# Two small attentions on one Trainium2 core: the value rows of the second half are made later, in other PSUM banks

## The edit

In both attentions TensorE makes the second half's value rows after the second weighing, and not ahead of the second half's scores. Their PSUM banks are 2 and 3 instead of 6 and 7; the first half's scores have been read from there by then (`scaled` 4). The scores of the second half now wait for keys and queries alone. On VectorE the two copies of these values out of PSUM move from ahead of the sums of group 3 to behind `up_to_exponent(4)`, that is, ahead of `up_to_exponent(5)`. The amount of work is the same.

```diff
+        VALUE_BANK = (4, 5, 2, 3)
...
-                            mm = nc.tensor.matmul(ps[:, 4 + g // 2, (g % 2) * D:(g % 2 + 1) * D],
+                            mm = nc.tensor.matmul(ps[:, VALUE_BANK[g // 2], (g % 2) * D:(g % 2 + 1) * D],
...
                 self.wait(pe, "k_kept_late", 4)
-                value_rows(1)
                 self.wait(pe, "q_kept", 4)
-                self.wait(pe, "v_kept", 8)
                 scores(1)
                 self.wait(pe, "scaled", 4)
-                for g in range(4):
-                    weigh(g)
+                weigh(0)
+                weigh(1)
+                value_rows(1)
+                weigh(2)
+                weigh(3)
+                self.wait(pe, "v_kept", 8)
                 weigh(4)
...
-                    v = ps[:, 4 + i, :].rearrange("p (g h a d) -> p g h a d", g=2, h=8, a=2)
+                    v = ps[:, VALUE_BANK[i], :].rearrange("p (g h a d) -> p g h a d", g=2, h=8, a=2)
...
                     if g == 4:
-                        keep_values(2)
-                        keep_values(3)
                         sums(3)
                         turn(2)
                         up_to_exponent(4)
+                        keep_values(2)
+                        keep_values(3)
                         continue
```

## The program it belongs to

```python
# first attention (with biases), on a per-sequence mix of x, layer-normalised
Q, K, V = split_heads(Xn @ Wq + bq), split_heads(Xn @ Wk + bk), split_heads(Xn @ Wv + bv)
scores = einsum('bhqd,bhkd->bhqk', Q, K) / sqrt(16)
A = softmax(where(causal, scores, -inf), axis=-1)
x = x + einsum('bhqk,bhkd->bhqd', A, V) @ Wo + bo
x = x + ffn(lora_ffn(x))
# second attention (no biases, q scaled by beta), its output feeds a linear attention
q, k, v = proj(h, Wq), proj(h, Wk), proj(h, Wv)
attn = softmax(causal(einsum(q * beta, k) / sqrt(16)), axis=-1)
out = einsum('bhqk,bhkd->bhqd', attn, v) @ Wo.T
...
```

## Baseline

| what | value |
|---|---|
| device time, median of 3 runs (lowest to highest) | 630.63 us (628.39 to 634.52) |
| the profiled execution's own time, and its span | 630.28 us, 628.5 us |
| busy share of the span: PE, DVE, ACT, POOL | 81%, 58%, 38%, 41% |
| the first attention | from 26.23 us (first key projection) to 84.52 us (last output projection) |
| the second attention | from 265.70 us to 320.40 us |
| first attention, granted TensorE clock from 41.00 to 44.00 us, during the late key projection that began at 41.12 us | 0.50 |
| the same from 44.00 to 53.00 us | 1.00 |

### Profiler output for the unedited kernel

The page is one execution under the profiler, slowest core; times in us unless marked ns, Lnnn a source line. Parts: engine busy times, 40 slices in busy tenths (PEclk is TensorE's granted clock), DMA queues, the critical chain, the costliest instruction groups (busy, mean ns, idle before and its releaser), DMA issues.

```text
span 628.5 us, 10567 instructions
## 1 busy us (share of the span) xinstructions
PE 508.0 (81%) x4069; PEld 372.6 (59%) x4069; DVE 364.0 (58%) x784; ACT 235.9 (38%) x510; POOL 258.7 (41%) x240
## 2 busy tenths in 40 slices
PE   2968799999998999998785399377899795089966
PEld 1546458886886888766432136355677493088856
DVE  2746667886786767547646247954658456133321
ACT  6124854442433433325920013363546341034430
POOL 5024635463442222145747700577641104635550
PEclk9978699999999999998697559857969976589997
DMA  4990053000000000010019929210000001298215
GB/s 159 407 397 13 3 158 104 1 1 1 0 1 0 1 1 2 0 53 2 1 49 244 234 79 365 71 41 18 22 17 1 3 1 44 95 342 277 99 56 198
DMA packets 25953, 55.95 MB, mean 89 GB/s; under 512 B 4728, under 2 KB 17169, under 8 KB 25008
## 3 DMA queue, kind: packets, MB, share of 16 engines
q1 hardware_dynamic: 19936, 45.06, 21.3%
q0 software_dynamic: 5968, 10.22, 5.8%
HBM read 44.24 MB, written 12.37 MB: 90 GB/s over the span
## 4 chain that ended last, share of the span: by engine, by line
PE 27%; issue 10%; DVE 6%; DMA 4%; SPq 2%; POOL 2%; ACT 1%; another core or an unknown queue 0%; DVEq 0%; ACTq 0%
PE ps L1322 4%; PE ps L1117 2%; PE ps L1319 2%; PE ps L1734 2%; PE ps L1332 2%; DMA work<-in_wE_dram 1%; PE ps L403 1%; DMA wmid<-in_wE_dram 1%; DVE work L1270 1%; PE ps L1107 1%; PE ps L1381 1%; PE ps L1093 1%; PE ps L1127 1%; POOL sorted L1790 1%; SPq L1903 1%
## 5 line engine op out<-in xcount | busy, mean ns | idle before, releaser
L691 PE MATMUL ps<-x_split,gate_up_split 128*128 128x512 f32 x408 | 102.1, 393 | 0.1
L691 PEld LDWEIGHTS ps<-x_split,gate_up_split 128*128 128x128 f32 x408 | 76.5, 188 | 18.3 <-issue 1.7
L884 POOL TENSOR_TENSOR gate_up_split<-wbig,gate_up_split 128x768 fp32r<-128x768 f32 (+1 forms) x25 | 42.7, 1710 | 71.5 <-ACT gate_up_split L824 71.5
L1920 POOL DMA_INDIRECT work<-new_kv,prepi x40 | 43.2, 1079 | 48.8 <-DMA new_kv<-work 37.7
L715 PE MATMUL ps<-hidden_split,down_split 128*128 128x512 f32 x168 | 46.4, 406 | 7.5 <-ACT hidden_split L873 6.0
L890 POOL TENSOR_TENSOR down_split<-wbig,down_split 128x384 fp32r<-128x384 f32 (+1 forms) x25 | 29.9, 1195 | 50.3 <-ACT down_split L831 50.2
L806 DVE TENSOR_TENSOR hidden_split<-work,hidden_split 128x512 fp32r<-128x512 f32 x34 | 31.1, 915 | 23.1 <-ACT hidden_split L873 23.1
L1793 POOL DMA_INDIRECT chosen<-work x31 | 30.5, 984 | 32.9 <-ACT work L1779 18.3
L715 PEld LDWEIGHTS ps<-hidden_split,down_split 128*128 128x128 f32 x168 | 32.3, 194 | 15.9 <-issue 8.8
L873 ACT ACTIVATE hidden_split<-work 128x512 fp32r<-128x512 f32 x34 | 21.4, 630 | 53.7 <-DVE work L801 53.7
L595 POOL TENSOR_TENSOR work<-work,prep 128x512 f32<-128x512 f32 x16 | 16.8, 1047 | 53.6 <-DVE prep L481 52.9
(11 more groups left out here) (309 smaller groups left out, 1144.0 us busy)
## 6 DMA issues: line engine op xcount, KB each, us to landing
wbig<-in_wE_dram SPq DMA_DIRECT2D x1, 6528.0 KB, 19.0
wbig<-in_wF_dram SPq DMA_DIRECT2D x1, 4992.0 KB, 21.4
wbig<-work SPq DMA_DIRECT2D x32, 128.0 KB
sorted<-wmid SPq DMA_DIRECT2D x1, 3999.0 KB, 16.0
wbig<-in_wG_dram SPq DMA_DIRECT2D x1, 3072.0 KB, 28.3
work<-in_wE_dram SPq DMA_DIRECT2D x6, 384.0 KB
work<-chosen SPq DMA_DIRECT2D x8, 256.0 KB, 4.6
work<-sorted SPq DMA_DIRECT2D x1, 1935.0 KB
```

The source lines that it names most:

```text
L691: mm = nc.tensor.matmul(o, gus[:, w % 2, a, 2 * m + k, :], xs[:, b, k, n * HALF:(n + 1) * HALF], start=(k == 0 and a == b), stop=(k == KC ...
L884: nc.gpsimd.tensor_tensor(gus[:, k % 2, 1, 0:self.gu_chunks], self.gate_up[:, :, j * P:(j + 1) * P], gus[:, k % 2, 0, 0:self.gu_chunks].bi ...
L1920: return nc.gpsimd.indirect_dma_start(dst, None, table, bass.IndirectOffsetOnAxis(ap=rows.bitcast(U32), axis=0), **({} if bound is None el ...
```

## Measured

New time over old: 1.0167, so slower.

| what | before | after |
|---|---|---|
| device time, median of 10 runs each, interleaved (lowest to highest) | 631.35 us (627.99 to 635.31) | 641.91 us (637.73 to 645.36) |
| ratio after to before, 95% interval | | 1.0167 (1.0127 to 1.0207) |
| span of the profiled execution | 628.5 us | 642.4 us |
| first attention: from the start of the late key projection to the start of the next stage's first matmuls | 41.12 to 84.36: 43.24 us | 41.20 to 90.84: 49.64 us |
| second attention: the same | 278.84 to 321.28: 42.44 us | 285.31 to 334.11: 48.80 us |

The change makes the kernel slower, by 10.6 us in the medians. In the profiled pair, 12.8 us of the 13.9 us by which the spans differ arise between these marks, 6.4 us in each attention. The profiled execution of after took 644.2 us, 2.3 us more than its median, so the pair shows a little more than the typical loss.

What follows compares the result with a forecast made beforehand. TensorE and the value-row copy bound up to the second half's scores, then the VectorE, GpSimd and ScalarE loop. Losing 3.1 us in the first attention and up to 3.4 in the second, 630.6 + 5 to 6.5 gave 635.8 us, range 630.5 to 639.5.

Steps and rivals of the forecast that it cites:

- the gain of 3.7 us in the first attention and 3.0 in the second: Second half's scores, freed of the value rows ahead, start and end earlier: 3.7 us in the first attention, 3.0 in the second.
- The late value rows at a clock that begins low and rises: TensorE's value rows after two weighings: 3 us at half speed plus 2 us at full speed, from about 59.1 to 64.1.
- The wait of VectorE and the way to place(3): VectorE's copies end at about 65.1 us, only then up_to_exponent(5) starts; place(3) comes at 68.6 instead of 65.46.
- The loop has no slack to win this back: Softmax loop of VectorE, GpSimd and ScalarE cannot recover the delay, so the first attention ends 3.1 us later.
- The strongest way to no slowdown: Clock stays at 2.4 GHz through scores and weighings, about 2.2 us; place(3) starts near 65.7 and the time is 630.5 us.

## Review

### Why the prediction was wrong

The prediction said slower, 635.8 us with a range of 630.5 to 639.5; measured were 641.91 us. The direction and the mechanism of the loss were right, and one term of the sum was not. The sum had a slip of its own as well: its terms, 3.1 us for the first attention and 3.1 to 3.4 us for the second, add up to 6.2 to 6.5 us, while the forecast was put at 5.2 us, and nothing in it gives a reason for the lower value. And though the forecast lay above the old time, the outcome that I held most likely was a change within 1% (0.57); what came, slower by 1.7%, had 0.38 with all that is slower by over 1%.

**The main cause of the slowdown** is VectorE's program order. VectorE has to copy the second half's values out of PSUM, and it handles the groups of the softmax loop one after the other (`up_to_exponent(5)` is its work on the sixth). The copies of the late values stand ahead of up_to_exponent(5), and the values come late. In the first attention VectorE starts up_to_exponent(5) at 68.14 us instead of 60.49, and the loop through GpSimd and ScalarE behind it reaches place(3) at 71.56 us instead of 65.46. With nothing changed but these copies, moved behind the work on group 6, the kernel took 629.68 us, 1.0022 (0.9973 to 1.0071) of the kernel before, against 1.0167 for the change as made. The new order of TensorE's work by itself costs nothing that stands clear of the noise. Inside that kernel the second attention is still 1.25 us longer than before (43.69 against 42.44 us), and the first is as long as before (43.12 against 43.24) only with the help of a higher clock.

**The step that failed: the gain of 3.7 us in the first attention and 3.0 in the second, by which the second half's scores, and so the first weighing behind them, would end earlier.** It took the 4.85 us that scores(1) had lasted as its length from wherever it starts. But inside these scores lay a standstill of 1.75 us marked "issue" (behind 205 of 256 pairs of matmul and weight load), and I did not ask what it was. The traces fit instructions that arrive in portions of 256: the page shows 33 packets of 0.016 MB in TensorE's instruction queue, the standstills lie exactly 128 pairs apart, and each ended 2.3 to 2.8 us behind a packet. Scores(1) is 512 short instructions, two portions. Started at 50.59 us it ran out of instructions after 93 pairs and again after 128 more, stood still for 2.73 and 2.05 us, and handed over to weigh(0), the first weighing, at 59.12 us, against 59.05 before. The gain was zero in the first attention. In the second, weigh(0) came 15.83 us behind the start of the late key projection instead of 16.30: 0.5 us. So 6.2 us of the 6.7 that I had counted as won did not come. Together with the 6.2 to 6.5 us of the terms as they stand that makes 12.4 to 12.7 us, and the two attentions of the profiled pair lost 12.8. (The medians differ by 10.6 us; the profiled execution of the changed kernel was 2.3 us above its median.) With the late value rows and their copies left out of the kernel before, the scores also started early, yet took 8.0 us in the first attention, and the kernel took 627.28 us, ratio 0.9969 (0.9930 to 1.0009), where my sum would have given 624: at their old place these matmuls filled time in which instructions were missing. With the value rows made at both places it took 636.87 us, 1.0118 (1.0050 to 1.0186) of before, and not more than the changed kernel.

**The late value rows at a clock that begins low and rises: right in size.** I put them at 5.0 us, partly at half speed. They took 4.59 and 4.75 us, in the first attention at a granted clock of 0.50 up to 64.5 us and 1.00 after it, against 3.62 us at full clock. The half-clock part was 1.8 us (62.71 to 64.5) where I had put 3.

**The wait of VectorE and the way to place(3): right in kind.** I had the copies end at 65.1 us and they ended at 68.2, later by just the 3.7 us not gained, less the 0.4 us by which the value rows were shorter and other tenths. From the start of up_to_exponent(5) to place(3) I had 3.5 us, and it was 3.42.

**"The loop has no slack to win this back": right for the change as made, not in general.** In the changed kernel place(3) is 6.1 us late and the attention 6.4. But with the copies moved behind the work on group 6, the loop of the first attention ran 1.2 us late and the attention was no longer than before: the first output projection ran at full clock, 1.98 instead of 3.24 us, a term that my sum did not have. In the second attention the clock fell again before this projection was through, 3.64 us instead of 2.88, and 1.25 us stayed.

**The strongest way to no slowdown** was a clock that stays high through scores and weighings. It stayed at 0.50 in the first two weighings of both attentions (3.66 us each pair). In the run with value rows at both places it was higher in the second attention's, 2.02 us. That kernel was still slower than before (1.0118), so a higher clock in one attention does not undo the loss; it is worth part of it, some 4 us over both attentions by the shorter weighings and value rows.

### What to carry to other kernels

Before a gain is booked for an earlier start, look at the "issue" gaps inside the block that starts earlier: a run of hundreds of short matmuls can be bound by the arrival of its instructions, and then long matmuls in front of it are free. When work moves to a later place on one engine, its consumer on another engine, which runs in program order, has to move as far; otherwise everything behind the consumer waits too, needed or not. Here the late values were needed three weighings later than where their copy stood.

### What the runs showed of the hardware that I had not expected

- TensorE stood still for 1.5 to 2.7 us at boundaries 256 instructions apart, without a semaphore to wait for and with a DMA share of 0.02 in the window of one standstill, so other traffic is not needed for it. Under heavy traffic the standstill was longer: both kernels stop for 4.88 us inside the first half's scores of the first attention, up to 40.70 us in before, at a DMA share of 0.96. The packet moved at 38.3 us there, 2.4 us ahead of the restart as elsewhere.
- A portion is not always there in time after a wait. With the scores held back by 4.92 us, TensorE still stood still after the same 93 pairs. The instruction packet that this piece needed came only once the scores had begun. In the kernel after, the queue list of 50 to 55 us has it and the one of 42 to 51 us does not; in the kernel before, it already came between 43 and 46 us. What starts the fetch so much earlier there is open. Up to the late queries the streams are alike; behind them stand 16 pairs of value rows and a wait for their copies, or neither. It is the value rows that go with the early packet: with them, but without that wait, it moved at 43.0 us, and with the late value rows left out it moved only at 51.9 us. The list of after, 50 to 55 us (queue, packets, MB, share):

```profile
q8 instruction: 1, 0.02, 1.2%
```

  and of before, 43 to 46 us:

```profile
q8 instruction: 1, 0.02, 2.3%
```

- During dense full-size matmuls in the middle of a stretch of small ones the clock rose from 0.50 to 1.00, and it stayed there from 63 to 81 us in the kernel with the late copies, through weighings that left TensorE partly idle, where the same weighings had run at 0.50 in the kernel before.
